# Filtered relu: filter matrices as TensorE's weights in the column upsampling and the last downsampling

### What is the reference?

```python
def _L1_conv_ref(x, b, up_filter, down_filter, gain, slope, clamp):
    x = x + b[None, :, None, None]
    fu = up_filter * UP                                                      # 12 taps, UP = DOWN = 2
    x = _conv1d(x, fu, axis=2, dilation=UP, pad=(PAD_LO, PAD_HI + UP - 1))   # rows:    64 -> 138
    x = _conv1d(x, fu, axis=3, dilation=UP, pad=(PAD_LO, PAD_HI + UP - 1))   # columns: 64 -> 138
    x = jnp.where(x >= 0, x, x * slope) * gain
    x = jnp.clip(x, -clamp, clamp)
    x = _conv1d(x, down_filter, axis=2, stride=DOWN)                         # 138 -> 64
    x = _conv1d(x, down_filter, axis=3, stride=DOWN)                         # 138 -> 64
    return x
```

### What was edited?

In the column upsampling the band matrix becomes the weights and the image moves: for the main part one matmul of 276 columns per channel of a pair replaces two of 138 columns, and in the tail the two operands change places. What stands on the partitions of the result is now the upsampled column instead of the row, so the two downsamplings change their axes, with the same matrices. In the last downsampling the filter matrix (69 x 64) becomes the weights and the data move (128 columns); the results of the two halves of the channels go to partitions 0 to 63 and 64 to 127. The output buffer, the stores, the row sums and the layout of `w_fc1` in the next layer follow from that.

```diff
--- before.py
+++ after.py
@@ -706,12 +706,12 @@
         leaky = sb("leaky", [128, 2, 2, CHUNKS])
         clipped = sb("clipped", [128, 2, 2, CHUNKS])
         rows_down = sb("rows_down", [HALF, 2, 2, 4, SIDE])
-        outbuf = sb("outbuf", [128, 2, 2, GROUP, SIDE])
+        outbuf = sb("outbuf", [128, 2, GROUP, 2, SIDE])
 
         up_ps = ps("up", [128, 2, 512])
         big_ps = ps("big", [128, 2, 2, 512])
         down_ps = ps("down", [128, 2, 4, SIDE])
-        out_ps = ps("out", [128, 2, GROUP, SIDE])
+        out_ps = ps("out", [128, GROUP, 2, SIDE])
 
         later_in, padded, cleared = sem("later_in"), sem("padded"), sem("cleared")
         up_done, rows_up_ready, big_done = sem("up_done"), sem("rows_up_ready"), sem("big_done")
@@ -731,8 +731,9 @@
                 sp.wait_ge(out_ready, n + 1)
                 for half in range(2):
                     first = half * HALF_IMAGES + n * 2 * GROUP
-                    sp.dma_start(out[first:first + 2 * GROUP, :, :].rearrange("(k c) h w -> (c h) k w", c=2),
-                                 outbuf[:, n % 2, half, :, :]).then_inc(stored[n % 2], 16)
+                    sp.dma_start(out[first:first + 2 * GROUP, :, :].rearrange("k h w -> h k w"),
+                                 outbuf[half * SIDE:(half + 1) * SIDE, n % 2, :, :, :].rearrange("p k c w -> p (k c) w")
+                                 ).then_inc(stored[n % 2], 16)
 
                 sp.wait_ge(stored[n % 2], 2 * 16 * (n // 2 + 1))
                 for half in range(2):
@@ -808,16 +809,15 @@
                     pe.wait_ge(cleared, u + 1)
                 else:
                     pe.wait_ge(leaky_ready, u - 1)
-                for half in range(2):
-                    for c in range(2):
-                        rows = slice(c * SIDE, (c + 1) * SIDE)
-                        pe.matmul(big_ps[:, u % 2, c, half * BIG:(half + 1) * BIG], rows_up[rows, u % 2, half, 0:128],
-                                  up_blocks[rows, c, :], start=True, stop=True)
+                for c in range(2):
+                    rows = slice(c * SIDE, (c + 1) * SIDE)
+                    pe.matmul(big_ps[:, u % 2, c, 0:2 * BIG], up_blocks[rows, c, 0:128],
+                              rows_up[rows, u % 2, :, :].rearrange("p a b -> p (a b)"), start=True, stop=True)
                 for half in range(2):
                     for c in range(2):
                         q = half * 2 + c
                         last = pe.matmul(big_ps[32 * q:32 * (q + 1), u % 2, 0, 2 * BIG:3 * BIG],
-                                         rows_up[:, u % 2, half, TAIL_FROM:BIG], up_blocks[:, c, :], start=True, stop=True)
+                                         up_blocks[:, c, TAIL_FROM:BIG], rows_up[:, u % 2, half, :], start=True, stop=True)
                 last.then_inc(big_done, 1)
 
             def down_rows(u):
@@ -839,11 +839,12 @@
                 pe.wait_ge(rows_down_ready, u + 1)
                 if u % GROUP == 0:
                     pe.wait_ge(out_ready, u // GROUP)
-                for half in range(2):
-                    for k in range(2):
-                        last = pe.matmul(out_ps[:, half, u % GROUP, :],
-                                         rows_down[:, u % 2, k, 2 * half:2 * half + 2, :].rearrange("p c h -> p (c h)"),
-                                         down_cols_sb[:, k, :], start=k == 0, stop=k == 1)
+                for k in range(2):
+                    for half in range(2):
+                        last = pe.matmul(out_ps[half * SIDE:(half + 1) * SIDE, u % GROUP, :, :].rearrange("p c w -> p (c w)"),
+                                         down_cols_sb[:, k, :],
+                                         rows_down[:, u % 2, k, 2 * half:2 * half + 2, :].rearrange("p c w -> p (c w)"),
+                                         start=k == 0, stop=k == 1)
                 last.then_inc(out_done, 1)
 
             up_rows(0)
@@ -880,7 +881,7 @@
             def sum_rows(n):
 
                 dve.wait_ge(out_ready, n + 1)
-                dve.tensor_reduce(row_sums[:, :, n * GROUP:(n + 1) * GROUP], outbuf[:, n % 2, :, :, :], AX.X,
+                dve.tensor_reduce(row_sums[:, n * GROUP:(n + 1) * GROUP, :], outbuf[:, n % 2, :, :, :], AX.X,
                                   ALU.add).then_inc(summed, 1)
 
             activate(0)
@@ -905,7 +906,7 @@
         MT = CE // 128
         wide = side + 2 * (K // 2)
         self.K, self.CR, self.CE, self.MT, self.PAIRS = K, CR, CE, MT, C // 2
-        self.xpad, self.row_sums = sb("xpad", [C, wide, wide]), sb("row_sums", [C, 2, self.PAIRS // 2])
+        self.xpad, self.row_sums = sb("xpad", [C, wide, wide]), sb("row_sums", [C, self.PAIRS // 2, 2])
         self.image_ones = sb("image_ones", [C, 2])
         self.fc1T, self.fc2 = sb("fc1T", [self.PAIRS, 2, CR]), sb("fc2", [C, K * K, CR])
         self.expT, self.shrT = sb("expT", [C, CE]), sb("shrT", [C, MT, C])
@@ -914,7 +915,7 @@
         self.l2w, self.l2b = sb("l2w", [C, 1]), sb("l2b", [C, 1])
         self.gamma, self.beta = sb("gamma", [C, MT]), sb("beta", [C, MT])
         self.loads = [
-            (self.fc1T[:, :, :], w_fc1T.rearrange("(j c) r -> j c r", c=2)), (self.image_ones[:, :], image_ones),
+            (self.fc1T[:, :, :], w_fc1T.rearrange("(c j) r -> j c r", c=2)), (self.image_ones[:, :], image_ones),
             (self.fc2[:, :, :], w_fc2), (self.expT[:, :], w_expandT),
             (self.shrT[:, :, :], w_shrinkT.rearrange("(m p) c -> p m c", p=128)),
             (self.centre[:, :], centering), (self.ident[:, :], ident),
```

### What does the profiler show before the change?

The page is one execution under the profiler, slowest core; times in us unless marked ns, Lnnn a source line. Parts: engine busy times, 40 slices in busy tenths (PEclk is TensorE's granted clock), DMA queues, the critical chain, the costliest instruction groups (busy, mean ns, idle before and its releaser), DMA issues. The chain is left out here.

```text
span 1201.0 us, 16842 instructions; the slowest of 8 cores (1191.5 to 1201.0 us)
## 1 busy us (share of the span) xinstructions
PE 1045.0 (87%) x6134; PEld 538.7 (45%) x6134; DVE 961.4 (80%) x964; ACT 699.0 (58%) x1210; POOL 476.4 (40%) x262
## 2 busy tenths in 40 slices
PE   6897989788888877769997898877899999999997
PEld 2333433333333323248885444533345555555553
DVE  0898989899999999935555988535999999999990
ACT  5654545555556552325552044423559989999896
POOL 0596888899989898900000011101510000000000
PEclk9887879999999999989997998888989999999998
DMA  5343545445565454322226400000600000000000
GB/s 140 76 102 76 99 95 95 95 100 101 100 98 104 97 108 105 80 47 36 37 37 107 158 1 1 0 0 2 140 20 2 1 10 1 2 10 2 10 2 10
DMA packets 62236, 69.27 MB, mean 58 GB/s; under 512 B 34684, under 2 KB 37449, under 8 KB 61513
## 3 DMA queue, kind: packets, MB, share of 16 engines
q1 hardware_dynamic: 61514, 68.07, 27.6%
q10 hardware_dynamic: 640, 0.13, 0.1%
HBM read 57.69 MB, written 3.67 MB: 51 GB/s over the span
## 5 line engine op out<-in xcount | busy, mean ns | idle before, releaser
L256 POOL TENSOR_TENSOR mb_weighted<-mb_states,mb_c_row 128x1024 f32<-128x1024 f32 x128 | 299.9, 2352 | 54.0 <-PE mb_y L466 40.6
L1833 DVE TENSOR_REDUCE at_unit_max<-at_shared 128x1 f32<-128x1024 f32 x256 | 294.8, 1217 | 9.6 <-PE at_shared L1706 8.8
L466 PE MATMUL mb_y<-mb_weighted,mb_ident 128*128 128x512 f32 x512 | 269.6, 650 | 30.9 <-POOL mb_weighted L256 30.7
L1624 ACT ACTIVATE at_probs<-at_scores 128x512 f16<-128x512 f32 x512 | 274.9, 606 | 18.4 <-PE at_scores L1734 11.5
L614 DVE TENSOR_TENSOR_SCAN mb_states<-mb_decay,mb_states,mb_slots 128x512 f32<-128x512 f32 x154 | 189.5, 1268 | 7.4 <-issue 0.4
L1734 PE MATMUL at_scores<-at_q_stack,at_k_stack 97*128 97x512 f16 x512 | 184.6, 383 | 0.1
L466 PEld LDWEIGHTS mb_y<-mb_weighted,mb_ident 128*128 128x128 f32 x512 | 100.1, 204 | 163.6 <-issue 94.7
L1745 PEld LDWEIGHTS at_out<-at_v_stack,at_probs 128*128 128x128 f16 x2048 | 115.7, 97 | 101.5 <-ACT at_probs L1624 30.9
L1706 PE MATMUL at_shared<-at_k_stack,at_q_stack 96*128 96x512 f16 x512 | 155.6, 385 | 3.0 <-DVE at_unit_max L1833 2.2
L341 ACT ACTIVATE mb_slots<-mb_delta,mb_A 128x512 f32<-128x512 f32 x80 | 52.0, 682 | 176.7 <-DVE mb_states L614 176.6
L1745 PE MATMUL at_out<-at_v_stack,at_probs 128*128 128x65 f16 x2048 | 143.6, 193 | 5.0 <-ACT at_summed L1631 4.3
(11 more groups left out here) (222 smaller groups left out, 1255.2 us busy)
## 6 DMA issues: line engine op xcount, KB each, us to landing
mb_c_row<-bc_rows SPq DMA_DIRECT2D x128, 256.0 KB, 4.9
mb_b_row<-bc_rows SPq DMA_DIRECT2D x40, 256.0 KB, 5.4
at_k_stack<-at_k_parts SPq DMA_DIRECT2D x24, 128.0 KB, 2.4
x<-fr_outbuf SPq DMA_DIRECT2D x16, 128.0 KB, 2.2
dk_xpad<-x SPq DMA_DIRECT2D x16, 128.0 KB
ak_sin<-in_sin_table SPq DMA_DIRECT2D x1, 2048.0 KB, 11.1
ak_cos<-in_cos_table SPq DMA_DIRECT2D x1, 2048.0 KB, 16.6
image<-mb_outbuf SPq DMA_DIRECT2D x120, 16.0 KB, 4.5
```

The lines of the kernel that those rows point to most:

```text
L256: pool.tensor_tensor(weighted[:, n % 2, :, :], states[:, :, n, :], c_sb[:, s % C_ROWS:s % C_ROWS + 1, :].broadcast_to([128, DT, T]), ALU.m ...
L466: pe.matmul(y_ps[:, dt, :], ident_sb[:, :], weighted[:, n % 2, dt, :], start=False, stop=n == STATES - 1).then_inc(summed, 1)
L1624: last = act.activation(probs[:, g % PROBS, j * T:(j + 1) * T], bank, ACT.Exp)
L1833: dve.tensor_reduce(unit_max[:, blk % 2, q_tile, span:span + 1], shared[:, bank, :], AX.X, ALU.max).then_inc(freed[bank], 1)
```

### What were the times without the change?

| | before |
|---|---|
| time, median of 3 runs | 1204.33 us (1203.99 to 1252.87) |
| profiled execution: its time | 1202.87 us |
| profiled execution: span of the slowest core | 1201.0 us |
| spans of cores 0 to 3, granted clock | 1199.7 to 1201.0 us, 0.929 to 0.931 |
| spans of cores 4 to 7, granted clock | 1191.5 to 1195.4 us, 0.952 to 0.954 |
| TensorE matmul busy, whole span | 1045.0 us (87%) |
| VectorE, ScalarE, GpSimd busy | 961.4, 699.0, 476.4 us |
| first start of a column upsampling, end of the last output copy | 526.2 us, 643.6 us |

### What was predicted before the run?

The forecast took TensorE to bound the filtered relu stage: 0.48 us less in the last downsampling and 0.06 more in the column upsampling make 0.42 us x 32 = 13 us, so 1191 us, range 1184 to 1199.

### Faster or slower?

The edit saved 0.59% of the run time.

| | before | after |
|---|---|---|
| time, median | 1204.3 us (4 runs) | 1197.7 us (1195.2 to 1198.3, 4 runs) |
| ratio to before | | 0.9941, 95% interval 0.9928 to 0.9955 |
| profiled execution: its time, span of the slowest core | 1202.87, 1201.0 us | 1195.24, 1193.4 us |

Some executions took over one per cent longer with two or more of the cores at a lower granted clock (one of the four before, 1252.9 us), and the ratio leaves them out.

What follows compares the result with a forecast made beforehand.

Steps and rivals of the forecast that it cites:

- TensorE bounds the stage, and nothing takes over: Filtered relu stage: TensorE busy all 30 us at full clock; the chain behind it has 0.71 us of slack.
- The last downsampling goes from 1.01 to 0.53 us, 0.48 less: Last downsampling of a unit: 64 weight columns, 128 moving; the main upsampling's 0.57 us scaled by 128/138 gives 0.53 us.
- The first downsampling stays as it is: First downsampling of each unit: given no term of its own in the forecast's sum, so no change counted.
- The column upsampling costs 0 to 0.12 us more, 0.06 in the middle: Main column upsampling: four instructions of 276 columns overlap less between row halves, 0 to 0.12 us more a unit.
- 32 units pass the gain on: Filtered relu stage: 0.42 us saved in each of 32 units comes off its end, 13 us.
- The stores are expected to change nothing: Stage's output stores: as many bytes in as large pieces, from 64 partitions instead of 128; nothing expected from that.
- What is won in the stage arrives at the end: Behind the filtered relu stage: no loss counted, the stage's whole 13 us taken off the kernel time.
- The way to a slower kernel that the forecast named: No column overlap (0.9 us), long upsampling instructions 0.25 us more, stores lengthen stage end: about 1210 us; slower by over 2%: 0.02.

### Why the forecast had the right direction and twice the size

The kernel went from 1204.3 to 1197.7 us (ratio 0.9941, interval 0.9928 to 0.9955), where 1191 was forecast. The time lies inside the forecast range, near its upper end, though five things in the sum were off (below); one of them was off in the other direction and so helped to stay inside, which is luck. **The main cause of the gain is that the last downsampling's matmuls now run on two column halves of TensorE's array side by side**: its eight instructions a unit take 0.59 us instead of 1.01. Three runs show it. With the last downsampling alone changed, a unit took the full change's 3.22 us. With the column upsampling alone changed it took 3.57, as before (3.56), and the stage 118.3 us for 118.4. With the same matmuls all put on one column half, the eight took 1.02 us and the kernel 1.0023 times its old time. So the exchange of the two operands without the overlap would have given nothing. What the total lacks against the stage was lost behind it, 1.0 us at the store and 2.4 us at a lower clock in the next layer.

Step by step:

- *TensorE bounds the stage, and nothing takes over.* Right. It is busy 30.00 of 30 us after the change as before, and the clipped tile is ready 0.36 us ahead of its use (0.71 before).
- *The last downsampling goes from 1.01 to 0.53 us, 0.48 less.* This step failed in size: it took 0.59 us, 0.42 less. The 0.53 us were those of the column upsampling's eight instructions on two row halves (0.57 us), scaled by columns, 128/138. A 512-column instruction of this kernel follows another after 0.43 us, so 138 columns are 0.116 us and 128 are 0.107. Four of them in a row are 0.46 us in the upsampling, which leaves 0.11 us over, and 0.43 in the last downsampling, which leaves 0.16. So it is not the scaling that missed (0.43 and 0.11 are 0.54), but the remainder, which is larger here. Single starts in the traces show where it lies. Both groups spend 0.21 us from their last pair of instructions to the next group, 0.10 more than a pair needs. In the last downsampling the second pair also comes 0.16 us after the first (585.94 and 586.10) and the others 0.11, while the upsampling has 0.12 throughout. The remainder is 0.16 us on one half (1.02) as on two (0.59).
- *The first downsampling stays as it is.* This stood in the sum as nothing, and it cost 0.09 us a unit (1.27 to 1.36 us), ahead of the first matmul with 64-column weights. With the 0.42 less and 0.01 less in the column upsampling that makes the 0.34 us gained. These 0.09 us and the 0.05 us between the first two pairs stand where the array changes from full-width weights to column halves. The 0.21 us stand at the end of a group, where with the change the weight loads of the next one are idle for 0.17 us. That the change of form is the reason is argued from this place alone, as no run varied it. The Trainium skill, "TensorEngine Tiling (Array Packing)", section "Key Properties", says that changing the tiling mode drains the engine, and the 0.21 us for 0.11 fit that. The same section says that different tiles can run in parallel, and the trace agrees, with 0.59 against 1.02 us. Its section "Performance Considerations" lists just this exchange of operands for a free size of 64, with column tiling by two; here the group became 1.7 times as fast (1.01/0.59).
- *The column upsampling costs 0 to 0.12 us more, 0.06 in the middle.* The lower end was right: 0.56 to 0.57 us for four instructions of 276 columns, as for eight of 138. Fewer, longer instructions overlap on the row halves as well as many short ones. The sum had counted 0.06 us a unit too much here, 2 us in all, and that hid part of what the two steps above had missed.
- *32 units pass the gain on.* Right: 0.34 us x 32 is 10.9 us, and the stage, from its first PSUM clear to its last output copy, fell from 118.4 to 107.9 us, 10.5 less.
- *The stores are expected to change nothing.* Wrong by 1 us on the slowest cores. With 64 partitions in place of 128 their issue takes 1.29 us for two instead of 0.92, and they land after 2.7 us instead of 2.2. Since the last group must be stored and read back before the next layer begins, the stretch from the last output copy to the next layer's first tap grew from 12.5 to 13.5 us on the slowest cores; it stayed at 12.5 with only the upsampling changed, where the stores are the old ones. On other cores of the changed kernel it was 13.0 to 14.4 us.
- *What is won in the stage arrives at the end.* This was taken for granted, and it failed by 2.4 us. In the next layer, the dynamic convolution, TensorE and VectorE each work out a share of the taps, and VectorE twice adds TensorE's share to its own. TensorE waits for the first of these joins, and then runs at 1.2 GHz for a number of instructions. Before the change the two joins lay 15.3 to 15.4 us apart on every core; with the stage shortened 13.8, some 15.3 or 16.7 us by core, and the slowest core always had 16.7 or 16.8. Granted clock over that stretch on the slowest core: 0.88 before, 0.80 after. That is 1.3 us of the 2.4; 0.8 us more went in one later stretch of the layer, where ten microseconds had a clock of 0.75 for 0.87. With three matmuls that nothing reads put into the wait, the clock between the joins was 1.00 and in the later stretch 0.87, the joins lay 13.9 us apart on the slowest core, and the last part of its span, from the first tap on, took 544.2 us instead of 548.0 (545.6 before the change). So the loss was shown to hang on the clock after the wait. The time of that kernel was 0.9909 of before, so 11 us instead of 7. Why a core gets the long or the short case was not tried. The changed stores alone don't bring it: with both column halves put on one, which keeps the new stores but not the shorter stage, all eight cores had 15.4 us.

The slowest cores of the two profiles add up: 0.5 us earlier at the start of the stage, 10.5 less in it, 1.0 more for the store, 2.4 more behind it, which makes 7.6, the difference of their spans (1201.0 and 1193.4 us). The stage ahead of the change shows no order by kernel: the slowest cores began the filtered relu at 522.1 to 526.7 us, the kernel before at 524.5. But that spread of 4.6 us from execution to execution is as large as what the total lacks, so the split above is that of two profiles and not of the medians.

The way to a slower kernel that the forecast named, column halves that don't overlap, was the right one to watch: the run with both halves put on one came to 1207 us. The long instructions of the column upsampling, which that forecast also counted, cost nothing.

### What carries over to other kernels?

When both operands of a matmul are narrow, put the one whose columns fit half the array into the weights and let the data move, with the results of two groups on different halves of the partitions; the overlap is what pays (0.59 against 1.02 us here), and the exchange of operands by itself gives nothing (1.02 against 1.01 before). Count such a group as columns per half plus a fixed part (0.16 us here, 0.11 in the group that the forecast scaled), and look at the group ahead too (0.09 us here). And follow a stage's gain past its end: a later wait of TensorE of 2 to 4 us can cost a different amount of slow clock on each core, and the slowest core is the time, so fill such a wait.

### What did the runs show of the hardware that was not expected?

- The order of the instructions didn't matter: two halves in turn, or all four of one half and then all four of the other, took 0.59 us alike, though four in a row on one half are 0.43 us by themselves. With all four of one half first, the eight still start in pairs 0.01 us apart, where two on one half start 0.11 us apart; so matmuls further back in the program started on the free half.
- Waits of TensorE that differ by 1.6 us (2.02 and 3.63) were followed by 12.4 and 15.35 us for the same 28 matmuls. But the wait alone doesn't tell: in the first profile of the changed kernel they took 13.8 us on a core that had waited 3.58 us, and in the second 15.4 on one that had waited 3.52. The Trainium skill, "TensorE: Matmul & The Clock Gate", Part 1, section "What's actually happening", says that the number of slow matmuls at a start varies from run to run of one kernel; here it varied from core to core of one execution in the same way, and the granted clock of the stretch, 0.80 to 1.00, agrees.
- A store from 64 partitions was slower to issue and to land than one from 128 of the same bytes in the same 256-byte pieces: 1.29 against 0.92 us for two issues, 2.7 against 2.2 us (median) from issue to landing.
